# Layernorm statistics of two graphs in one bn_stats, with the scaling of the variance on GpSimd

**Profile.** The page is one execution under the profiler, slowest core; times in us unless marked ns, Lnnn a source line. Parts: engine busy times, 40 slices in busy tenths (PEclk is TensorE's granted clock), DMA queues, the critical chain, the costliest instruction groups (busy, mean ns, idle before and its releaser), DMA issues.

```text
span 996.9 us, 18030 instructions
## 1 busy us (share of the span) xinstructions
PE 891.6 (89%) x5080; PEld 692.6 (69%) x5080; DVE 891.2 (89%) x1800; ACT 701.0 (70%) x1291; POOL 836.6 (84%) x683
## 2 busy tenths in 40 slices
PE   4699899988899988998889988899889998899994
PEld 4587677766777766776667766676667766677773
DVE  4689999999999998899989999899999999999886
ACT  1676668677777777777776777777668677777774
POOL 4398888898888988889988898789988898878885
PEclk9799999999999999999999999999999999999997
DMA  5212340333203332133321333113340222303331
GB/s 132 75 33 64 69 90 3 78 78 79 65 12 76 78 77 59 24 75 75 75 54 33 75 74 75 46 34 74 75 91 27 53 54 54 54 12 64 64 60 58
DMA packets 187787, 60.95 MB, mean 61 GB/s; under 512 B 136838, under 2 KB 187660, under 8 KB 187676
## 3 DMA queue, kind: packets, MB, share of 16 engines
q1 hardware_dynamic: 185856, 58.74, 27.0%
q10 hardware_dynamic: 1756, 0.86, 0.3%
q0 software_dynamic: 64, 0.07, 0.1%
HBM read 17.70 MB, written 8.39 MB: 26 GB/s over the span
## 4 chain that ended last, share of the span: by engine, by line
POOL 28%; DVE 23%; issue 21%; PE 15%; ACT 6%; DMA 3%; DVEq 2%; ACTq 0%; POOLq 0%; SPq 0%
POOL diff L836 11%; POOL diff L841 9%; DVE half L734 4%; DVE h L762 3%; DVE cand L748 3%; DVE y L662 3%; POOL rstd L819 3%; DVE cand L758 3%; POOL h_lo L829 3%; POOL xd L849 2%; DMA nat<-half 2%; ACT n_gate L591 2%; DVE agg_lo L753 2%; DVE s L653 1%; DVE deg_sum L689 1%
## 5 line engine op out<-in xcount | busy, mean ns | idle before, releaser
L836 POOL TENSOR_TENSOR diff<-h,n_gate 128x512 f32<-128x512 f32 x160 | 237.6, 1485 | 82.3 <-DVE h L762 42.9
L591 ACT ACTIVATE n_gate<-cand,miscT 128x512 f32<-128x512 f32 x160 | 115.9, 724 | 191.6 <-DVE cand L758 190.8
L841 POOL TENSOR_TENSOR diff<-diff,z_gate 128x512 f32<-128x512 f32 x160 | 225.9, 1412 | 14.0 <-ACT z_gate L550 1.8
L829 POOL TENSOR_TENSOR h_lo<-h,h_hi 128x512 fp32r<-128x512 f32 x160 | 215.3, 1346 | 24.0 <-ACT h_hi L585 20.8
L762 DVE TENSOR_TENSOR h<-n_gate,diff 128x512 f32<-128x512 f32 x160 | 158.2, 989 | 31.0 <-POOL diff L841 31.0
L748 DVE SCALAR_TENSOR_TENSOR cand<-ps_hn,miscT,r_gate 128x512 f32<-128x512 f32 x160 | 118.5, 741 | 16.4 <-ACT r_gate L555 9.8
L555 ACT ACTIVATE r_gate<-ps_r,bias_rz 128x512 f32<-128x512 f32 x160 | 108.7, 679 | 15.3 <-PE ps_r L360 15.3
L758 DVE TENSOR_TENSOR cand<-ps_in,cand 128x512 f32<-128x512 f32 x160 | 108.8, 680 | 7.0 <-PE ps_in L360 6.9
L753 DVE TENSOR_TENSOR agg_lo<-ps_agg,agg_hi 128x512 fp32r<-128x512 f32 x160 | 108.6, 679 | 5.1 <-ACT agg_hi L560 4.7
L734 DVE SCALAR_TENSOR_TENSOR half<-h,half 128x512 f16<-128x512 f32 x128 | 104.0, 813 | 7.0 <-ACT half L544 7.0
L550 ACT ACTIVATE z_gate<-ps_z,bias_rz 128x512 f32<-128x512 f32 x160 | 107.3, 670 | 2.0 <-issue 2.0
(11 more groups left out here) (121 smaller groups left out, 2420.0 us busy)
## 6 DMA issues: line engine op xcount, KB each, us to landing
adj_raw<-in_adj_dram SPq DMA_DIRECT2D x32, 256.0 KB, 2.9
x_raw<-in_x_dram SPq DMA_DIRECT2D x32, 256.0 KB, 3.3
out_dram<-w SPq DMA_DIRECT2D x32, 256.0 KB, 2.4
nat<-half SPq DMA_TRANSPOSE x128, 3.1
weight_in<-in_L_gnn_weight_dram ACTq DMA_DIRECT2D x1, 320.0 KB, 8.6
w_ih_in<-in_L_gnn_w_ih_dram ACTq DMA_DIRECT2D x1, 192.0 KB, 7.7
w_hh_in<-in_L_gnn_w_hh_dram ACTq DMA_DIRECT2D x1, 192.0 KB, 10.9
w_in<-in_L_gnn_W_dram ACTq DMA_DIRECT2D x1, 64.0 KB
```

Source lines behind the costliest of these rows:

```text
L591: nc.scalar.activation(n_gate[:, s % 2, :], cand[:], ACT.Tanh, bias=biasT[:, 2:3]).then_inc(n_done, 1)
L829: nc.gpsimd.tensor_tensor(h_lo[:, s1 % QUADS, :], h[:, s1 % QUADS, :], h_hi[:, s1 % QUADS, :].bitcast(F32), ALU.subtract)\
L836: nc.gpsimd.tensor_tensor(diff[:], h[:, (s - 1) % QUADS, :], n_gate[:, (s - 1) % 2, :], ALU.subtract).then_inc(diff_done, 1)
L841: nc.gpsimd.tensor_tensor(diff[:], diff[:], z_gate[:], ALU.mult).then_inc(zdiff_done, 1)
```

**Old kernel.**

| | value |
|---|---|
| median of 3 runs | 999.88 us (998.56 to 1000.58) |
| span of the profiled execution | 996.9 us |
| instructions | 18030 |
| PE busy | 891.6 us (89%) |
| VectorE (DVE) busy | 891.2 us (89%) |
| GpSimd (POOL) busy | 836.6 us (84%) |
| ScalarE (ACT) busy | 701.0 us (70%) |

**Task.**

```python
def _layernorm(x, axis=-1, eps=1e-05):
    m = jnp.mean(x, axis=axis, keepdims=True)
    v = jnp.var(x, axis=axis, keepdims=True)
    return (x - m) / jnp.sqrt(v + eps)

# first block (B graphs)
A = adj * alpha[0] + eye
d = A.sum(axis=2) ** -0.5
norm_A = d[:, :, None] * A * d[:, None, :]
x = _layernorm(x + relu(einsum('bij,bjf->bif', norm_A, x) @ W.T + b))

# second block
A = (adj != 0)
h = x
for l in range(5):
    m = einsum('bnd,de->bne', h, weight[l])
    agg = einsum('bij,bid->bjd', A, m)
    r, z = sigmoid(i_r + h_r), sigmoid(i_z + h_z)   # i_* from agg, h_* from h
    n = tanh(i_n + r * h_n)
    h = (1 - z) * n + z * h
out = _layernorm(x + h * nodemask[..., None])
```

**Modification.** One bn_stats now reads two graphs, 256 elements, in turn: the view puts an element of the first graph on the even places and the element of the second on the odd ones. The instruction keeps count, mean and count times variance of the even and of the odd places apart, so these are the two graphs' own statistics and nothing is merged: the drains and the bn_aggr instructions go. The mean is read from the statistics directly, and GpSimd multiplies the third value by 1/128 ahead of adding epsilon. The statistics have a place for each quad now, so statistics wait for the shift of the group before instead of the last merging.

```diff
--- before.py
+++ after.py
@@ -81,6 +81,9 @@
+        one_pth = sb("one_pth", [P, BATCH])
+        var0 = sb("var0", [P, QUADS, BATCH])
+        var1 = sb("var1", [P, QUADS, BATCH])
...
-        stats0 = sb("stats0", [P, BATCH, 6])
-        mv0 = sb("mv0", [P, QUADS, BATCH, 2])
+        stats0 = sb("stats0", [P, QUADS, BATCH, 3])
...
-        stats1 = sb("stats1", [P, BATCH, 6])
-        mv1 = sb("mv1", [P, QUADS, BATCH, 2])
+        stats1 = sb("stats1", [P, QUADS, BATCH, 3])
...
@@ -620,17 +623,13 @@
                                                    msg_hi[:, l, :].bitcast(F32), ALU.mult, ALU.subtract)\
                         .then_inc(msg_lo_set, 1)
-            def norm_stats(src, stats):
-                for b in range(BATCH):
-                    nc.vector.bn_stats(stats[:, b, :], src[:, quad_cols(b)])
-            def norm_aggregate(stats, mv, mv_sem):
-                dve.drain()
-                for b in range(BATCH):
-                    last = nc.vector.bn_aggr(mv[:, b, :], stats[:, b, :])
-                last.then_inc(mv_sem, 1)
+            def norm_stats(src, stats, stats_sem):
+                for b in range(0, BATCH, 2):
+                    both = src[:, b * P:(b + 2) * P].rearrange("p (t c) -> p c t", t=2)
+                    last = nc.vector.bn_stats(stats[:, b:b + 2, :].rearrange("p t v -> p (t v)"), both)
+                last.then_inc(stats_sem, 1)
             def group(g, par, before, here, after):
                 for s in range(STEPS):
@@ -677,10 +676,8 @@
                     def statistics(k):
                         wait(dve, s0_done, QUADS * (g + 1) + k + 1)
-                        wait(dve, mv0_done, QUADS * (g + 1) + k)
-                        norm_stats(s0[:, k, :], stats0)
-                        if not here:
-                            norm_aggregate(stats0, mv0[:, k, :, :], mv0_done)
+                        wait(dve, shift0_done, QUADS * g + k + 1)
+                        norm_stats(s0[:, k, :], stats0[:, k, :, :], stats0_done)
                     def degree(k):
                         m = QUADS * (g + 1) + k
@@ -703,11 +700,8 @@
                         k = last_at(s, LAST_STATS, here)
                         if before and k is not None:
-                            if k > 0:
-                                dve.wait_ge(mv1_done, QUADS * (g - 1) + k)
-                            norm_stats(w[:, k, :], stats1)
-                            norm_aggregate(stats1, mv1[:, k, :, :], mv1_done)
+                            wait(dve, w_done, QUADS * (g - 1) + k + 1)
+                            norm_stats(w[:, k, :], stats1[:, k, :, :], stats1_done)
                     if setup_slot(s, TURN_SLOT, before, here):
                         turn_weights()
@@ -719,13 +713,13 @@
                     k = next_at(s, NORMED, here)
                     if after and k is not None:
                         wait(dve, rstd0_done, QUADS * (g + 1) + k + 1)
-                        nc.vector.scalar_tensor_tensor(shift0[:, k, :], mv0[:, k, :, 0], -1.0,
+                        nc.vector.scalar_tensor_tensor(shift0[:, k, :], stats0[:, k, :, 1], -1.0,
                                                        rstd0[:, k, :], ALU.mult, ALU.mult)\
                             .then_inc(shift0_done, 1)
                     k = last_at(s, LAST_NORMED, here)
                     if before and k is not None:
                         wait(dve, rstd1_done, QUADS * (g - 1) + k + 1)
-                        nc.vector.scalar_tensor_tensor(shift1[:, k, :], mv1[:, k, :, 0], -1.0,
+                        nc.vector.scalar_tensor_tensor(shift1[:, k, :], stats1[:, k, :, 1], -1.0,
                                                        rstd1[:, k, :], ALU.mult, ALU.mult)\
                             .then_inc(shift1_done, 1)
@@ -738,8 +732,6 @@
                     if after and here:
                         if next_quad(RESIDUAL + 1) is not None:
                             into_s0(next_quad(RESIDUAL + 1))
-                        if next_quad(STATS + 1) is not None:
-                            norm_aggregate(stats0, mv0[:, next_quad(STATS + 1), :, :], mv0_done)
                     if here:
                         wait(dve, hn_mm, n + 1)
@@ -807,13 +799,16 @@
                 .then_inc(scalars_in, 16)
             pool.dma_start(b0_rows[:], b0.rearrange("(a n) -> a n", a=1).to_broadcast([P, P])).then_inc(scalars_in, 16)
             nc.gpsimd.memset(eps_tile[:], EPS).then_inc(consts_set, 1)
+            nc.gpsimd.memset(one_pth[:], 1.0 / P).then_inc(consts_set, 1)
             nc.gpsimd.memset(minus_half[:], -0.5).then_inc(consts_set, 1)
-            pool.wait_ge(consts_set, 2)
-            def norm_scale(mv, mv_sem, ve, ve_sem, rstd, rstd_sem, m, k):
-                wait(pool, mv_sem, m + 1)
-                nc.gpsimd.tensor_tensor(ve[:, k, :], mv[:, k, :, 1], eps_tile[:], ALU.add)\
+            pool.wait_ge(consts_set, 3)
+            def norm_scale(stats, stats_sem, var, var_sem, ve, ve_sem, rstd, rstd_sem, m, k):
+                wait(pool, stats_sem, m + 1)
+                nc.gpsimd.tensor_tensor(var[:, k, :], stats[:, k, :, 2], one_pth[:], ALU.mult).then_inc(var_sem, 1)
+                wait(pool, var_sem, m + 1)
+                nc.gpsimd.tensor_tensor(ve[:, k, :], var[:, k, :], eps_tile[:], ALU.add)\
                     .then_inc(ve_sem, 1)
                 wait(pool, ve_sem, m + 1)
                 nc.gpsimd.tensor_tensor(rstd[:, k, :], ve[:, k, :], minus_half[:], ALU.pow)\
@@ -861,13 +856,13 @@
                         m = QUADS * (g + 1) + k
                         wait(pool, x1_done, m - QUADS + 1)
-                        norm_scale(mv0, mv0_done, ve0, ve0_done, rstd0, rstd0_done, m, k)
+                        norm_scale(stats0, stats0_done, var0, var0_done, ve0, ve0_done, rstd0, rstd0_done, m, k)
                     k = last_at(s, LAST_RSTD, here)
                     if before and k is not None:
                         m = QUADS * (g - 1) + k
-                        norm_scale(mv1, mv1_done, ve1, ve1_done, rstd1, rstd1_done, m, k)
+                        norm_scale(stats1, stats1_done, var1, var1_done, ve1, ve1_done, rstd1, rstd1_done, m, k)
             over_groups(pool, group)
```

More of the change, by code:

```diff
@@ L163, in resnorm_graph_kernel @@
         s0_done = sem("s0_done")
-        mv0_done = sem("mv0_done")
+        stats0_done = sem("stats0_done")
+        var0_done = sem("var0_done")
+        var1_done = sem("var1_done")
         ve0_done = sem("ve0_done")
@@ L197, in resnorm_graph_kernel @@
         w_done = sem("w_done")
-        mv1_done = sem("mv1_done")
+        stats1_done = sem("stats1_done")
         ve1_done = sem("ve1_done")
```

**After the run.** Run time went up by 1.2%.

The changed kernel takes 1011.29 us (1010.17 to 1011.92) against 999.54 us, a ratio of 1.0115 with a 95% interval of 1.0101 to 1.0129: 1.15% slower. The forecast was 981 us.

The account below looks back on a forecast made before the run. No single engine was taken to bound the kernel, with VectorE tightest in steps that hold statistics. The terms 22 - 6 + 3 = 19 us less gave 981 us, range 962 to 997 us.

Parts of the forecast that it names:

- VectorE's saving: VectorE's statistics, aggregates and drain, 1.23 us, become two instructions of about 0.7 us: about 0.55 us per quad, 35 us in all.
- How much of that saving reaches the end: Of VectorE's 35 us about 22 us count, since some steps are carried by GpSimd's passes over diff.
- GpSimd's added time: A 128x4 multiply on GpSimd ahead of rstd, 0.203 us, with a wait about 0.25 us, 64 times: 16 us.
- How much of that reaches the end: Of GpSimd's added 16 us about 6 us reach the end, the rest hidden by its waits.
- The 3 us from waits of GpSimd that would end: First norm's statistics complete one step earlier; GpSimd's 13.4 us of waiting on aggregates mostly goes, bringing about 3 us.
- The way to the other side: GpSimd is the real carrier, freed VectorE time becomes waiting, its 16 us arrive in part: about 1006 us; slower, chance 0.09.

**Why the prediction was wrong.**

The main cause of the loss is the added multiply by 1/128 on GpSimd, with its semaphore wait, in front of rstd. Put into the kernel before by itself, with VectorE's work unchanged, it took 1012.24 us, 1.15% more (1.0080 to 1.0151), as much as the changed kernel's 1.15%; the change with only the multiply left out took 998.71 us, within noise of before (ratio 0.9970 to 1.0013). In what follows cand is VectorE's candidate for the new h, and h_lo, diff and ve are GpSimd's low part of h, its two passes over 128x512 elements and the variance plus epsilon. The shift is VectorE's last small instruction of a norm, behind rstd. The "first norm" is that of the next group, the "last norm" that of the group before, and a quad is four graphs; lengths "of a quad" are those of the four of a group's 20 steps in which the norms of one quad are dealt with.

- **VectorE's saving, forecast at 35 us.** Its size was right. From the first norm's statistics to the next cand 1.88 us passed before and 1.42 after, and the last norm's statistics with their merging took 1.24 us up to the next instruction, where two instructions take 0.67: about 0.46 + 0.57 = 1.03 us a quad, 33 us in all. The 0.67 us, from the start of the pair over 512 interleaved elements to the next instruction, are what the forecast had as 0.7; four took 0.78. A contiguous pair of that length was not run, so what the strided order costs by itself stays open.

- **How much of that saving reaches the end, forecast at 22 of 35 us. This step failed.** It is none that can be measured: with the multiply left out, the saving alone gave a ratio of 0.9991, and its interval includes 1. The argument was that VectorE runs these steps with gaps below 0.1 us and is therefore the limit. But an engine without gaps is not always an engine that works. Behind the statistics stands the shift, a 128x4 instruction that takes 0.13 to 0.16 us in the eight places where no 128x512 instruction of GpSimd runs beside it. Here it took 0.97 us and ended when GpSimd's h_lo ended: 466.25 + 0.97 = 467.22 us, and 465.94 + 1.27 = 467.21 us for h_lo. With VectorE's saving in place and no multiply, it ended at 465.84 us and h_lo at 465.82 us. Of the 64 shifts 56, all but those eight, end within 0.06 us of a GpSimd instruction over 512 elements that they overlap. So the wait was hidden in the duration of a small instruction. The test: with about 10 us of VectorE work added behind the last norm's statistics the kernel took 1001.01 us, a ratio of 1.0019 (1.0002 to 1.0036), while the shift shrank from 0.97 to 0.71 us. The Trainium skill, SBUF — State Buffer, section SBUF: two separate sides, states that VectorE and GpSimd share a port pair as an exclusive lock, that a VectorE instruction with two SBUF inputs takes it against a GpSimd instruction that reads SBUF, and that the later of the two blocks until the first is done. The shift has two such inputs, it started 0.31 us behind the start of h_lo and ended with it, so the trace agrees. Taking the lock away was not tried.

- **GpSimd's added time, forecast at 0.25 us each, 16 us in all.** Somewhat too small. From the first small instruction of the computation of rstd to h_lo the first norm takes 1.98 us instead of 1.62 and the last 1.94 instead of 1.60: 0.35 us each, or 22 us over 64. Of this 0.20 us are the multiply and 0.08 the time to the next instruction; the rest comes with small instructions that now run beside an addition of VectorE.

- **How much of that reaches the end, forecast at 6 us. This step failed too.** The forecast counted on GpSimd's waits to hide most of it. GpSimd does wait, for instance 1.20 us for ScalarE's n_gate, but that lies ahead of the stretch in which the multiplies stand; from there through both rstd computations it does not wait. In the quad read row by row all of it arrives: 0.70 us more on GpSimd, and its four steps grew from 24.47 to 25.18 us; the quads beside it grew by 0.85 and 0.60 us. In the fourth quad GpSimd waited 0.59 us for ScalarE's h_hi and VectorE 0.45 us for TensorE's hn product before, and nothing is lost there. So a group grew from 119.85 to 121.81 us. That the place decides and not the number was shown by putting 64 such multiplies into the 1.20 us wait ahead of diff in the kernel before, of which 0.81 us were left: 1000.83 us, ratio 0.9987 to 1.0019, with GpSimd busy 849.9 us, nearly the 852.7 us of the changed kernel.

- **The 3 us from waits of GpSimd that would end.** They are not seen. The first norm's statistics do come earlier, but GpSimd has no time for them earlier: in the steady state it reached ve without waiting before too. Its wait on the statistics fell only from 13.4 us to 9.2 us, both in 6 places, in the first 40 us and at the end.

- **The way to the other side** named GpSimd as the real carrier and VectorE's freed time as waiting for it. That mechanism is what happened; only its price, 1006 us, was too low, as it still let part of GpSimd's time be hidden. Its chance of 0.09 was much too small: the added instruction stands where GpSimd, once started, waits for nobody.

**What to carry to other kernels.**

Before moving work between two nearly full engines, find the stretch in which both the removed and the added instructions stand, and ask which engine has no wait through all of it; totals and busy shares over the span said little here, since 64 added instructions cost 1.15% in one place and nothing in another. An engine without gaps can still be waiting inside an instruction: a 128x4 instruction that takes 1 us, and ends with another engine's, is a wait, so compare its time with its shortest and its end with what the neighbour is doing. An added small instruction cost its duration, the time to the next instruction behind its semaphore, and what it collided with: here 0.35 us, where the row said 0.20.

**What the hardware showed.**

- In the kernel before, 56 of 64 shifts and 30 of 32 of the deg instructions (VectorE's node degrees), all of 128x4, end within 0.06 us of a GpSimd 128x512 instruction that they overlap. The other shifts take 0.13 to 0.16 us and the other two deg 0.23 us; those that end with GpSimd take up to 1.26 and 1.33 us.
- It also goes the other way. A GpSimd addition or multiplication of 128x4 takes 0.20 us, but 0.65 us when it started while VectorE added n_gate and diff to h. In the changed kernel the multiply ran from 467.78 to 468.43 us and VectorE's addition from 467.44 to 468.36 us:

```profile
467.44 0.92 DVE L754 TENSOR_TENSOR h<-n_gate,diff 128x512 f32<-128x512 f32 x1
```

- The rstd behind it is then shorter, 1.01 us in the changed kernel instead of 1.37 before, so the collision moves from one small instruction to another and adds little by itself: the change without the multiply, in which ve takes 0.65 us, has a quad of 24.56 us against 24.47.
- bn_stats over 256 interleaved elements took 0.419 us against 0.274 us over 128 contiguous ones (means of 64 and 128 instructions), less than twice as long.
